# Order of two loads in one DMA queue, masked keys made on ScalarE, zero regions split in time

### What is the reference?

```python
# 1: state-space layer (x is added twice: inside and outside)
xn = layernorm(x) * ln_gamma + ln_beta
h_t = dA * h_(t-1) + dB * xn_t ;  y_t = C . h_t + D * xn_t     # per feature, 64 states
x = layernorm(x + (x + y @ W_out.T + b_out))
# 2: cross-attention, scores clipped to +-50, mask on the queries
q, k, v = x @ W_q.T, ctx @ W_k.T, ctx @ W_v.T                  # 16 heads of 8
x = layernorm(x + softmax(clip(q k.T / sqrt(8))) v @ W_o.T)
# 3: feed-forward, weights rounded to -1/0/1 by their mean |w|, activations to 8 bits
x = layernorm(x + bitlinear(silu(bitlinear(x, w_gate)) * bitlinear(x, w_up), w_down))
```

### What was edited?

The loads of `Wf` (768 KB) and `xp` (1 MB) are issued after the Toeplitz load and the second shift instead of before them. ScalarE makes the four masked copies of the keys itself, from PSUM, with the mask as its per-partition scale; the plain copy `KT` and VectorE's sixteen products are gone. ScalarE's order becomes keys 0, two shifts, keys 1, two shifts, keys 2 and 3. GpSimd zeroes two of the four row regions at its start, and the other two where all four were.

```diff
--- before.py
+++ after.py
@@ -77,7 +77,6 @@
         wsum, mw, wsc = (sb(n, [128, 3]) for n in ("wsum", "mw", "wsc"))
 
         ctxs = x1T[:, :, :].rearrange("p (c b) t -> p c (b t)", c=4)
-        KT = sb("KT", [128, B, T])
         KM = sb("KM", [128, 4, B, T])
         QT = sb("QT", [128, 3, 2, T])
         Vc = sb("Vc", [128, B, D])
@@ -142,7 +141,7 @@
         wsum_ready, wsum_done, mw_ready = sems("wsum_ready wsum_done mw_ready")
         dve_did, pool_did = sems("dve_did pool_did")
 
-        k_proj, v_proj, k_ready, km_ready, vc_ready = sems("k_proj v_proj k_ready km_ready vc_ready")
+        k_proj, v_proj, km_ready, vc_ready = sems("k_proj v_proj km_ready vc_ready")
         q_proj, q_ready = sems("q_proj q_ready")
         v_ready, scored, exped, clipped, pv_done, os_ready = sems("v_ready scored exped clipped pv_done os_ready")
         c1_done, rd_ready, on_ready, c2_done, ot_ready, c3_done, s2_ready = sems(
@@ -175,8 +174,6 @@
                              ctxT[:, 1024 * c:1024 * c + 1024]).then_inc(ld_ctx[c], 16)
             sp.wait_ge(const_set, 1)
             sp.dma_start(kpad[:, 0:(L - 1) * 32], zrow[:, :]).then_inc(kz_dma, 16)
-            sp.dma_start(Wf[:, :, :], wfn).then_inc(ld_f, 16)
-            sp.dma_start(xp[:, :, :], xprm).then_inc(ld_xp, 16)
 
             def shift(half):
 
@@ -195,6 +192,8 @@
             sp.dma_start(Tz[:, :, :, :].rearrange("p c r d -> p c (r d)"),
                          bass.AP(kpad.tensor, 0, [[32, 128], [KROWS * 32, 4], [1, L * 32]])).then_inc(tz_dma, 16)
             shift(1)
+            sp.dma_start(Wf[:, :, :], wfn).then_inc(ld_f, 16)
+            sp.dma_start(xp[:, :, :], xprm).then_inc(ld_xp, 16)
             sp.dma_start(mk8[:, :], mask).then_inc(ld_mask, 16)
 
             for n in range(PAIRS):
@@ -229,11 +228,18 @@
                 did(g.tensor_scalar(ve[:, s], mv[:, s, 1], LN_EPS, None, ALU.add))
                 signal(g.tensor_tensor(rs[:, s], ve[:, s], neghalf[:, s], ALU.pow), ready, i + 1)
 
+            def clear_rows(k):
+
+                i, a, b = ((1, 96, 128), (2, 64, 128), (3, 64, 128), (3, 32, 64))[k]
+                signal(g.memset(U[a:b, i, :, :], 0.0), u_zero, k + 1)
+
+            clear_rows(0)
+            clear_rows(1)
             for i in range(4):
                 norm_terms(i, slice(4 * i, 4 * i + 4), var0, mv0, ve0, rs0, rstd0)
 
-            for k, (i, a, b) in enumerate(((1, 96, 128), (2, 64, 128), (3, 64, 128), (3, 32, 64))):
-                signal(g.memset(U[a:b, i, :, :], 0.0), u_zero, k + 1)
+            clear_rows(2)
+            clear_rows(3)
 
             pool.wait_ge(ld_xp, 16)
             pool.wait_ge(ld_rows, 16)
@@ -312,8 +318,10 @@
 
             def keys_evac(c):
                 act.wait_ge(k_proj, c + 1)
-                a.activation(KT[:, 4 * c:4 * c + 4, :], PB[c % 2][:, :].rearrange("p (b t) -> p b t", b=4),
-                             ACT.Copy).then_inc(k_ready, 1)
+                for m in range(4):
+                    ins = a.activation(KM[:, m, 4 * c:4 * c + 4, :], PB[c % 2][:, :].rearrange("p (b t) -> p b t", b=4),
+                                       ACT.Copy, scale=rowmask[:, m:m + 1])
+                ins.then_inc(km_ready, 1)
                 act.wait_ge(v_proj, c + 1)
                 a.activation(Vc[:, 4 * c:4 * c + 4, :], PB[3 - c % 2][:, :].rearrange("p (b d) -> p b d", b=4),
                              ACT.Copy).then_inc(vc_ready, 1)
@@ -328,14 +336,15 @@
             standardise(U[:, 0], 1, range(4, 8), nb0_ready, rs0, nb0, xhat_ready)
             act.wait_ge(k_done, 1)
             a.activation(KS[0:104, :, :], PB[2][0:104, :].rearrange("p (r d) -> p r d", d=32), ACT.Copy).then_inc(ks_ready, 1)
+            act.wait_ge(ld_rmask, 16)
             keys_evac(0)
             shift(0, 2)
             shift(0, 3)
+            keys_evac(1)
             shift(1, 2)
             shift(1, 3)
-
-            for c in range(1, 4):
-                keys_evac(c)
+            keys_evac(2)
+            keys_evac(3)
 
             def x1T_evac(i):
                 act.wait_ge(x1t_done, i + 1)
@@ -538,13 +547,6 @@
                                                  in1=betaB, op0=ALU.mult, op1=ALU.add)
                 ins.then_inc(z_ready, 1)
 
-            dve.wait_ge(ld_rmask, 16)
-            for c in range(4):
-                dve.wait_ge(k_ready, c + 1)
-                for m in range(4):
-                    ins = v.tensor_scalar(KM[:, m, 4 * c:4 * c + 4, :], KT[:, 4 * c:4 * c + 4, :],
-                                          rowmask[:, m:m + 1], None, ALU.mult)
-                ins.then_inc(km_ready, 1)
             dve.wait_ge(ld_f, 16)
             v.tensor_reduce(wsum[:, :], Wf[:, :, :], AX.X, ALU.add, apply_absolute_value=True).then_inc(wsum_ready, 1)
 
@@ -752,7 +754,7 @@
             for c in range(4):
                 pe.wait_ge(ld_ctx[c // 2], 16)
                 if c >= 2:
-                    pe.wait_ge(k_ready, c - 1)
+                    pe.wait_ge(km_ready, c - 1)
                     pe.wait_ge(vc_ready, c - 1)
                 mm(PB[c % 2][:, :], Wk, ctxs[:, c, :]).then_inc(k_proj, 1)
                 if c == 1:
@@ -776,7 +778,7 @@
                     ins = mm(PA[32 * j:32 * j + 32, 64 * c:64 * c + 64].rearrange("p (b i) -> p i b", i=NL),
                              Tz[:, j, :, c], U[:, :, :, 32 * j + c])
             ins.then_inc(conv_done, 1)
-            pe.wait_ge(k_ready, 4)
+            pe.wait_ge(km_ready, 4)
             pe.wait_ge(mw_ready, 1)
 
             def out_weights(i):
```

### What does the profiler show before the change?

One profiled execution on the slowest core, in us unless ns is written; L12 is line 12 of the kernel. 1 busy time (PEld: TensorE's weight loads), 2 busy tenths in 40 slices (PEclk: granted clock), 3 DMA queues, 4 the chain that ended last, 5 costly groups with the idle time before them and its releaser, 6 DMA issues.

```text
span 179.4 us, 4848 instructions
## 1 busy us (share of the span) xinstructions
PE 115.2 (64%) x1898; PEld 85.7 (48%) x1898; DVE 137.7 (77%) x380; ACT 104.6 (58%) x201; POOL 74.5 (42%) x111
## 2 busy tenths in 40 slices
PE   0061964576748386889998998797624866666450
PEld 0051543576736164667766776675402543333230
DVE  6999789998797613346687777788758899999941
ACT  3890495000016646665866667656584899998540
POOL 3489999991046500111332313303211055555552
PEclk9999999697899967899999999999995799999965
DMA  3796498000000000000000000000000000000001
GB/s 95 262 420 266 116 295 238 22 0 4 0 0 0 5 0 0 4 0 4 4 4 0 5 4 0 4 0 4 2 4 0 0 30 25 22 23 24 28 29 58
DMA packets 3807, 8.97 MB, mean 50 GB/s; under 512 B 677, under 2 KB 1830, under 8 KB 3658
## 3 DMA queue, kind: packets, MB, share of 16 engines
q1 hardware_dynamic: 3786, 8.67, 14.3%
HBM read 6.75 MB, written 1.13 MB: 44 GB/s over the span
## 4 chain that ended last, share of the span: by engine, by line
PE 32%; DVE 31%; ACT 22%; issue 11%; POOL 2%; ACTq 0%; DVEq 0%; POOLq 0%
PE PA L738 16%; PE PB L738 11%; ACT Tz L358 8%; DVE KM L545 7%; DVE sm L681 5%; DVE U L673 4%; DVE st L485 2%; DVE U L694 2%; ACT U L325 2%; ACT x L310 2%; PE PB L928 2%; ACT X L305 2%; PE PB L862 1%; ACT U L365 1%; ACT P L303 1%
## 5 line engine op out<-in xcount | busy, mean ns | idle before, releaser
L358 ACT ACTIVATE Tz<-PA 128x1024 f32<-128x1024 f32 x32 | 32.7, 1028 | 18.9 <-PE PA L738 18.9
L593 DVE TENSOR_SCALAR Tz<-Tz 128x1024 f32<-128x1024 f32 x32 | 22.3, 696 | 18.5 <-ACT Tz L358 18.5
L738 PE MATMUL PA<-QT,KM 32*128 32x128 f32 x512 | 19.9, 294 | 6.4 <-ACT Tz L358 6.4
L738 PEld LDWEIGHTS PA<-QT,KM 32*128 32x128 f32 x512 | 17.1, 196 | 9.8 <-issue 9.8
L545 DVE TENSOR_SCALAR KM<-KT,rowmask 128x512 f32<-128x512 f32 x16 | 19.2, 1287 | 1.6 <-ACT KT L315 1.6
L928 PE MATMUL PB<-Ws,U 128*128 128x128 f32 x64 | 10.8, 304 | 12.9 <-ACT U L434 12.9
L255 POOL COPY vx<-Vc 128x128 f32<-128x128 f32 x16 | 5.7, 356 | 32.0 <-PE PB L738 31.3
L310 ACT ACTIVATE x<-x,nb,rs 128x128 f32<-128x128 f32 x12 | 5.0, 483 | 22.9 <-POOL nb L268 22.9
L738 PE MATMUL PB<-Tz,vx 128*32 128x128 f32 x512 | 18.1, 284 | 0.0
L738 PEld LDWEIGHTS PB<-Tz,vx 128*32 128x32 f32 x512 | 13.6, 113 | 3.7 <-issue 2.5
L928 PEld LDWEIGHTS PB<-Ws,U 128*128 128x128 f32 x64 | 7.4, 150 | 16.2 <-ACT U L434 16.2
(11 more groups left out here) (106 smaller groups left out, 264.9 us busy)
## 6 DMA issues: line engine op xcount, KB each, us to landing
Tz<-kpad SPq DMA_DIRECT2D x1, 2048.0 KB, 11.3
U<-xrev SPq DMA_DIRECT2D x4, 256.0 KB, 4.1
x1T<-ctxT SPq DMA_DIRECT2D x2, 512.0 KB, 7.2
xp<-xprm SPq DMA_DIRECT2D x1, 1024.0 KB, 11.6
out<-U SPq DMA_DIRECT2D x8, 128.0 KB, 1.9
Wf<-wfn SPq DMA_DIRECT2D x1, 768.0 KB, 9.7
U<-U SPq DMA_DIRECT2D x2, 384.0 KB, 8.0
Ws<-heads_w SPq DMA_DIRECT2D x1, 384.0 KB, 6.4
```

The costliest lines, as they stand in the source:

```text
L358: a.activation(Eb[:, u % 4, :], PA[:, 1024 * (u % 2):1024 * (u % 2) + 1024], ACT.Exp, scale=float(DH) ** -0.5).then_inc(exped, 1)
L593: v.tensor_scalar(Eb[:, u % 4, :], Eb[:, u % 4, :], E50, EM50, ALU.min, ALU.max).then_inc(clipped, 1)
L738: return t.matmul(o, l, r, start=start, stop=stop)
```

### What were the times without the change?

| what | us |
|---|---|
| time, median of 3 runs (lowest, highest) | 181.95 (181.29, 181.96) |
| the profiled execution's own time | 181.18 |
| its span in the trace | 179.4 |
| `ctx` loads issued (1 MB in two) | 5.09 to 6.57 |
| `KS` copied out of PSUM, ScalarE | 17.70 to 18.30 |
| issue of the `Tz` load (2 MB), SyncE | 20.80 to 21.21 |
| issue of the mask load, SyncE | 21.94 to 22.58 |
| zeroing of `U` rows, GpSimd, 4 memsets | 14.68 to 22.22 |
| `xp` additions, GpSimd, 8 operations | 22.30 to 32.56 |
| zeroing of `vx` and first copies of V, GpSimd | 32.62 to 41.27 |
| masked keys, VectorE, 16 operations | 20.36 to 40.06 |
| shifted copies, ScalarE, 4 operations | 21.98 to 26.28 |
| first scores, TensorE | 64.35 |
| busy PE / DVE / ACT / POOL | 115.2 / 137.7 / 104.6 / 74.5 |

### What was expected?

The prediction took a chain up to the first scores as the bound: small matmuls, DRAM trip, convolution, first norm. Gains of 2.43 and some 2.5 us, mostly lost to GpSimd, summed to about 2 us: 179.8 us, range 176.8 to 183.2.

### What happened to the run time?

The edit cost 2.9% of the run time.

| | before | after |
|---|---|---|
| time, median (lowest, highest), us | 181.95 (181.29, 184.1) | 187.29 (185.81, 188.95) |
| ratio after to before, 95% interval | | 1.029 (1.023 to 1.036) |
| the profiled execution's own time, us | 181.18 | 186.54 |
| its span, us | 179.4 | 184.8 |
| terms of the first norm begin, GpSimd | 51.25 | 54.23 |

The account below looks back on a forecast made before the run.

Parts of the forecast that it names:

- The wait in the middle of the convolution, for VectorE's sums of the weights, goes: Convolution's second half: the 2.43 us standstill, while VectorE is busy with masked keys, goes with the keys on ScalarE.
- About 2.5 us of TensorE's stall among the small matmuls come back, and the convolution starts that much earlier: Small matmuls: of TensorE's 4.25 us stall some 2.5 us come back; Toeplitz load and convolution start that much earlier.
- The early zeroing is free: GpSimd's start: zeroing moved there adds no time.
- The residual lands near 35.2 us: DMA queue: behind the Toeplitz load the residual lands near 37.7 us, or 35.2 with the 2.5 us gained.
- Behind it GpSimd has 9.7 us of additions: GpSimd after the residual: 9.7 us additions, about 3 memsets, 1.5 copies; first norm's terms at about 49.4, against 51.25 before.
- VectorE is ready for the norm at about 46 us: First norm: VectorE would be ready at about 46 us, so most of the two gains is lost to GpSimd.
- Everything behind the convolution keeps its length: Everything behind the chain that runs through convolution and first layer norm to the first scores should keep its length.
- The way to a slower kernel that the prediction named: TensorE's stall stays, memsets keep 7.0 us; GpSimd arrives at about 55.9, 4.6 late; about 186 us; slower had chance 0.18.

### Why was the prediction wrong?

The forecast was 179.8 us, 2 us faster; the kernel takes 187.3, ratio 1.029 (1.023 to 1.036). The main cause is the residual's load (`xp`) behind the Toeplitz load (`Tz`): with this one load put back in front, and all else of the change kept, the ratio to the kernel before is 0.988 (0.979 to 0.997). GpSimd works on the residual before it supplies the first layer norm's terms, and these came at 54.23 instead of 51.25 us.

- *The wait in the middle of the convolution, for VectorE's sums of the weights, goes.* Right: 2.43 us before, none after. With both loads put back and only the keys on ScalarE and the split zeroing kept, the ratio is 0.987 (0.977 to 0.996).
- *About 2.5 us of TensorE's stall among the small matmuls come back, and the convolution starts that much earlier.* Right for the stall, too large for the convolution: 4.25 us became 1.81 (1.81 to 2.75 in the four further runs with the loads in this order). The Toeplitz load was issued 2.49 us earlier (18.31 instead of 20.80), but the convolution started only 1.72 us earlier (31.48 instead of 33.20). It waited for the second shifted copy of x that the DMA makes (`U`), issued only 1.96 us earlier (19.30 instead of 21.26), as VectorE's last operation on its source ended at 19.27. The forecast read the stall as instructions that arrive late. The DMA between 12.9 and 17.0 us, before and then after:

```profile
DMA packets 217, 1.41 MB, mean 345 GB/s; under 512 B 30, under 2 KB 30, under 8 KB 92
```

```profile
DMA packets 23, 0.05 MB, mean 12 GB/s; under 512 B 8, under 2 KB 8, under 8 KB 21
```

  The last packet of instructions ahead of TensorE's return came between 15.7 and 16.1 us before (return at 17.05), through a crowded DMA, and between 13.3 and 13.7 us after (return at 14.59). With only the residual back in front the stall was 3.19 us, with both loads 4.53; there the return came 1.7 to 2.6 us behind the last such packet, not about 1.1. So the rows allow the reading and do not show it: that TensorE waits for such a packet was not tested.
- *The early zeroing is free.* Right: it ran from 2.13 to 5.80 us, and GpSimd's next work began at 6.94.
- *The residual lands near 35.2 us.* Right: GpSimd began on it at 35.75. The sum has a slip: by the distance of the two landings before, 2.27 us for the residual's 1 MB, weights and residual need 4.0 us and not 4.4, which gives 34.8.
- *Behind it GpSimd has 9.7 us of additions.* This step failed: the eight were busy for 13.91 us (14.46 from first to last, 10.26 before). The 9.7 us were read where the additions lay ahead of the convolution; moved 13 us back they lie beside it and beside VectorE's rounding of the weights. With VectorE's rounding held back, an addition beside the convolution took 1.77 us and the same one after it 1.04, and the eight 12.84 in sum; with either operand of the convolution packed (read as neighbouring elements instead of elements 128 or 32 apart), the first took 1.05 or 1.06 instead of 1.67, and the eight 10.08 or 10.39. So the convolution makes the greater part of the 4.2 us, and VectorE's rounding the rest. The zeroing (2.44 us, 3 forecast) and the copies (1.37 us, 1.5 forecast) were about as expected; they ran after the convolution, which had also stood beside the 7.0 us of zeroing before, so this does not show that VectorE's products had slowed it. So the norm's terms started at 54.23 us, not at 49.4, and not at 51.25 as before.
- *VectorE is ready for the norm at about 46 us.* This missed too, unseen behind GpSimd: it was ready at 48.23. Of the 2.2 us, 0.8 are the convolution's later start, and 1.4 the rounding, which GpSimd's additions slowed (its first three operations took 4.81 us instead of 2.49) and which stands ahead of the transposes.
- *Everything behind the convolution keeps its length.* This failed too. TensorE idled for 8.55 us ahead of the first norm's transposes (2.69 before), and its granted clock was 0.71 from 50 to 56 us and 0.50 from 56 to 62 instead of 1.00 in both; the same eight output products took 1.92 us at 0.50 and 1.06 at 1.00. From the norm's terms to the first scores it took 1.60 us longer. With GpSimd's zeroing and copies taken ahead of the wait for the load, the terms came at 51.32 us, as before, and the first scores still 1.55 us late: that kernel's ratio is 1.008 (1.004 to 1.011). The last 0.8 us of the profiled difference lie behind the first scores and were not traced to one cause.

The way to a slower kernel that the prediction named, GpSimd late at the norm and about 186 us, ends near where the kernel ended, but by other means, so the agreement is luck: it had the stall stay and the zeroing keep its 7.0 us beside VectorE's products, and neither happened.

A rule that would have forbidden the slow additions: the Trainium skill (SBUF — State Buffer, section on who interferes with whom) states that only the port pair shared by VectorE and GpSimd causes contention between engines, and that TensorE and ScalarE never wait on anyone. By that rule the additions beside the convolution alone would take about 1.04 us, and the measured 1.77 us with VectorE's rounding held back do not agree; nor does ScalarE's copy of V, before and beside the convolution in the kernel after:

```profile
29.76 0.61 ACT L326 ACTIVATE Vc<-PB 128x512 f32<-128x512 f32 x1
...
33.21 1.24 ACT L326 ACTIVATE Vc<-PB 128x512 f32<-128x512 f32 x1
```

### What carries over to other kernels?

A load that is moved back in a queue moves its consumer and all that stands behind the consumer in the same engine's order; follow that order to the next result that another engine waits for, and first move work that does not need the load ahead of the wait. A duration read from a profile holds for its neighbours there: ask what will run beside the work in its new place. An engine that comes late into a serial stage can also cost more than its delay: here TensorE idled for 8.55 us, its granted clock fell to 0.50, and the stage behind took 1.60 us longer.

### What did the runs show of the hardware?

- Matmuls whose two operands are both read with wide steps (here weights of 32 elements 32 apart, moving operand of 64 elements 128 apart, float32) slow VectorE, ScalarE and GpSimd beside them: the sum of the weights took 2.95 us beside them (1.75 with either operand packed), ScalarE's copy of V 1.24 us instead of 0.61 (0.67 with either packed), an addition of GpSimd 1.77 instead of 1.04. Why packing either one is enough stays open.
- GpSimd's additions and VectorE's rounding slow each other: three operations of VectorE took 3.93 us beside the additions with the convolution over, and 2.38 to 2.49 beside the convolution with GpSimd idle.
- The steps cost TensorE as well. The first 128 matmuls of the convolution took 6.13 us as they are, 4.88 with the weights packed and 3.68 with the moving operand packed; the second 128, at a granted clock of 1.00, took 6.14, 4.87 and 3.17. The Trainium skill (SBUF — State Buffer, section on the DMA port swizzle) states that accesses within one 16-byte line run at full rate and each step to a new line pays; the direction agrees with these rows.
- TensorE's granted clock was 1.00 from 50 to 56 us in the three kernels where TensorE idled there for 2.69 to 2.71 us ahead of the first norm's transposes. Where it idled for 5.98 us, it was 0.63 from 50 to 56 and 0.80 from 56 to 62; where it idled for 8.55 us, 0.71 and 0.50.
